# The last experts' outputs: scattered apart and combined in SBUF, or added into one sum in memory

## The edit

Two columns are now kept beside each sorted row: the number of the token's row in the output, the same for both of its experts, and its weight. ScalarE takes the tanh of half the gap of the two logits, and VectorE makes the weights of a group of four tiles from it; the rows are scattered after that. Before the ninth load of rows, SyncE stores x with the shared part into the buffer of sums. VectorE multiplies by the weight where it copied a tile's output, and GpSimd's scatter adds into the buffer of sums, each one after the one before it has landed, the first after x has been stored. At the end SyncE and ScalarE each copy one half of the sums from memory to the output, and the loads, the weights and the weighted sums behind the loop are gone.

```diff
-        self.slots = [nc.dram_tensor(f"slot_rows{n}", (SLOTS, ROW), F32, kind="Internal").ap() for n in range(2)]
+        self.slots = [nc.dram_tensor(f"slot_rows{n}", (SLOTS, width), F32, kind="Internal").ap()
+                      for n, width in enumerate((ROW, WEIGHTED_ROW))]
...
-        def load_outputs(engine, k):
-
-            for s in range(LANES):
-                engine.wait_ge(out_stored[s], 16 * len(range(s, SLOT_TILES, LANES)))
-            for q in range(PAIRS):
-                at = (k * NT + q * PAIR) * P
-                engine.dma_start(got[:, q * PAIR:(q + 1) * PAIR, k, :],
-                                 outputs_d[at:at + WIDE, :].rearrange("(t p) d -> p t d", p=P)).then_inc(got_loaded[q], 16)
+        def store_result(engine, half):
+
+            for lane in range(LANES):
+                engine.wait_ge(out_stored[lane], 16 * len(range(lane, SLOT_TILES, LANES)))
+            at = part(half, PAIRS // 2 * WIDE)
+            engine.dma_start(core.out[at, :], sums_d[at, :]).then_inc(x_stored, 16)
...
             for n in range(SLOT_TILES):
                 s = n % ROW_LANES
+                if n == ROW_LANES:
+                    for q in range(PAIRS):
+                        sp.wait_ge(shared_y_added, q + 1)
+                        sp.dma_start(sums_d[part(q, WIDE), :].rearrange("(t p) d -> p t d", p=P),
+                                     x[:, part(q, PAIR), :]).then_inc(sums_stored, 16)
...
-            load_outputs(sp, 0)
-            for q in range(PAIRS):
-                sp.wait_ge(combined, K * PAIR * (q + 1))
-                sp.dma_start(core.out[q * WIDE:(q + 1) * WIDE, :].rearrange("(t p) d -> p t d", p=P),
-                             x[:, q * PAIR:(q + 1) * PAIR, :]).then_inc(x_stored, 16)
-            sp.wait_ge(x_stored, 16 * PAIRS)
+            store_result(sp, 0)
+            sp.wait_ge(x_stored, 32)
...
+            def bend_gaps(i):
+                act.wait_ge(gaps_ready, i + 1)
+                act.activation(gap[:, :], gap[:, :], ACT.Tanh, scale=0.5).then_inc(gaps_bent, 1)
...
             for i in range(PAIRS):
                 if i:
                     copy_heads(i - 1, 1)
+                if i >= 2:
+                    bend_gaps(i - 2)
...
             copy_heads(last, 1)
+            bend_gaps(last - 1)
             act.preload_act_table(ACT.Silu)
...
             shared_gate(1)
+            bend_gaps(last)
...
+            def weigh(i):
+                vec.wait_ge(gaps_bent, i + 1)
+                for k in range(K):
+                    vec.tensor_scalar(xn_all[:, k, part(i, PAIR), D + 1], gap[:, :], k - 0.5, 0.5, ALU.mult,
+                                      ALU.add).then_inc(weights_ready, 1)
...
             shared_multiply(0)
+            weigh(last)
             place(last)
...
-                    vec.tensor_copy(y[:, lane, :], bank[OUT][:, 0:D]).then_inc(out_copied, 1)
+                    vec.tensor_scalar(y[:, lane, :], bank[OUT][:, 0:D], row[:, (n - 2) % ROW_LANES, D + 1:D + 2], None,
+                                      ALU.mult).then_inc(out_copied, 1)
 
             unrolled_tiles(SLOT_TILES, step)
-            make_weights()
-            for t in range(NT):
-                if t % PAIR == 0:
-                    vec.wait_ge(got_loaded[t // PAIR], 16 * K)
-                for k in range(K):
-                    if k:
-                        vec.wait_ge(combined, K * t + k)
-                    vec.scalar_tensor_tensor(out=x[:, t, :], in0=got[:, t, k, :], scalar=weight[:, t, k:k + 1],
-                                             in1=x[:, t, :], op0=ALU.mult, op1=ALU.add).then_inc(combined, 1)
...
+                    pool.wait_ge(weights_ready, 2 * i + 2)
...
             for n in range(SLOT_TILES):
                 lane = n % LANES
                 pool.wait_ge(out_copied, n + 1)
-                pool.indirect_dma_start(out=outputs_d, out_offset=bass.IndirectOffsetOnAxis(
+                if n:
+                    pool.wait_ge(out_stored[(n - 1) % LANES], lane_count(n - 1, (n - 1) % LANES))
+                else:
+                    pool.wait_ge(sums_stored, 16 * PAIRS)
+                pool.indirect_dma_start(out=sums_d, out_offset=bass.IndirectOffsetOnAxis(
                     ap=row[:, n % ROW_LANES, D:D + 1].bitcast(U32), axis=0),
-                    in_=y[:, lane, :], in_offset=None).then_inc(out_stored[lane], 16)
+                    in_=y[:, lane, :], in_offset=None, compute_op=ALU.add).then_inc(out_stored[lane], 16)
```

More of the change, by code:

```diff
@@ L43 @@
 ROW = D + 1
+WEIGHTED_ROW = ROW + 1
 F0, F1, FS = 176, 512, 128
@@ L1609, in attention_and_experts_layer @@
     w, ff, tables = core.xat, core.ffn[1], core.moe_tables
-    rows_d, outputs_d = core.slots[1], core.outputs[1]
+    rows_d, sums_d = core.slots[1], core.outputs[1]
     chunks = F1 // P
@@ L1640, in attention_and_experts_layer @@
         updT = sb("updT", [P, 2, 2 * S])
-        xn_all = sb("xn_all", [P, K, NT, ROW])
+        xn_all = sb("xn_all", [P, K, NT, WEIGHTED_ROW])
         rxT = sb("rxT", [P, PAIRS, WIDE])
@@ L1652, in attention_and_experts_layer @@
         ones_b = sb("ones_b", [P, P], BF16)
-        soft = sb("soft", [P, NT, E + 1])
-        denom = sb("denom", [P, NT])
-        weight = sb("weight", [P, NT, K])
+        gap = sb("gap", [P, PAIR])
         in_tile = sb("in_tile", [P, E, PAIR])
@@ L1678, in attention_and_experts_layer @@
         y = xn
-        row = kT[:, :, :, :].rearrange("p i g t -> p (i g t)")[:, 0:ROW_LANES * ROW].rearrange("p (n c) -> p n c", c=ROW)
+        row = kT[:, :, :, :].rearrange("p i g t -> p (i g t)")[:, 0:ROW_LANES * WEIGHTED_ROW].rearrange("p (n c) -> p n c", c=WEIGHTED_ROW)
         loop = prob[:, :, :, :, :].rearrange("p s h a t -> p (s h a t)")
@@ L1683, in attention_and_experts_layer @@
                                   for n in range(4))
-        got = loop[:, 8 * WIDE:16 * WIDE].rearrange("p (t k d) -> p t k d", t=NT, k=K)
-        blank = loop[:, 8 * WIDE:8 * WIDE + BLANK * ROW].rearrange("p (n c) -> p n c", c=ROW)
+        blank = loop[:, 8 * WIDE:8 * WIDE + BLANK * WEIGHTED_ROW].rearrange("p (n c) -> p n c", c=WEIGHTED_ROW)
         mask_loaded = sem("mask_loaded")
@@ L1731, in attention_and_experts_layer @@
         gaps_ready = sem("gaps_ready")
-        soft_ready = sem("soft_ready")
+        gaps_bent = sem("gaps_bent")
+        weights_ready = sem("weights_ready")
         rows_placed = core.rows_placed[1]
@@ L1754, in attention_and_experts_layer @@
         out_stored = core.out_stored[1]
-        got_loaded = [sem(f"got_loaded{q}") for q in range(PAIRS)]
-        combined = sem("combined")
+        sums_stored = sem("sums_stored")
         x_stored = sem("x_stored")
@@ L1793, in _ @@
             sp.wait_ge(heads_ready, 2 * PAIRS)
-            sp.dma_start(blank, core.arg["blank"].bitcast(F32).rearrange("p (n c) -> p n c", c=ROW)).then_inc(blank_loaded, 16)
+            sp.dma_start(blank, core.arg["weighted_blank"].bitcast(F32).rearrange("p (n c) -> p n c", c=WEIGHTED_ROW)).then_inc(blank_loaded, 16)
             sp.wait_ge(blank_loaded, 16)
@@ L2226, in step @@
                     copy_h(n - 1)
-                if n == SLOT_TILES:
-                    act.wait_ge(gaps_ready, 1)
-                    act.activation(soft[:, :, :], soft[:, :, :], ACT.Exp).then_inc(soft_ready, 1)
             copy_row(0)
             unrolled_tiles(SLOT_TILES, step)
-            load_outputs(act, 1)
+            store_result(act, 1)
         @block.vector
@@ L2301, in pick @@
                                                     in1=among, op0=ALU.mult, op1=ALU.add))
+                wait_tiles(vec, weights_ready, 2 * i)
+                vec.tensor_tensor(gap[:, :], best[:, tokens, 1], best[:, tokens, 0], ALU.subtract).then_inc(gaps_ready, 1)
                 vec.tensor_tensor(picked_b[:, :, :], onehot[:, :, 0, :], onehot[:, :, 1, :], ALU.add).then_inc(picks_ready, 1)
@@ L2398, in _ @@
                 if i >= 2:
+                    weigh(i - 2)
                     place(i - 2)
@@ L2418, in _ @@
             last = PAIRS - 1
+            weigh(last - 1)
             place(last - 1)
@@ L2438, in _ @@
             shared_multiply(3)
-            find_gaps()
             add_shared(3)
@@ L2480, in _ @@
             core.wait_loaded(pool, "ffn0")
-            pool.tensor_copy(xn_all[:, :, :, D].bitcast(U32), core.output_rows[:, :].rearrange("p (k t) -> p k t", k=K)
+            pool.tensor_copy(xn_all[:, :, :, D].bitcast(U32), core.output_rows[:, 0:NT].unsqueeze(1).to_broadcast([P, K, NT])
                              ).then_inc(rows_named, 1)
@@ L2563, in constants @@
     c["blank"] = blank.reshape(P, -1)
+    c["weighted_blank"] = np.concatenate([blank, np.zeros((P, BLANK, 1), np.uint32)], 2).reshape(P, -1)
     row = p % HEAD_ROWS
```

## The computation

```python
logits = xn @ router_w
probs = jax.nn.softmax(logits, axis=-1)
topv, topi = jax.lax.top_k(probs, K)                     # K = 2
topv = topv / jnp.sum(topv, axis=-1, keepdims=True)
comb = jnp.sum(jax.nn.one_hot(topi, E, dtype=xn.dtype) * topv[..., None], axis=1)
out = jnp.zeros_like(xf)
for e in range(E):                                       # E = 8
    out = out + comb[:, e:e + 1] * _swiglu(xn, gate_up_w[e], down_w[e])
out = out + _swiglu(xn, shared_gate_up_w, shared_down_w)
...
x = x + _L1_ffn_ref(...)
```

## Where the time went without the edit

| | |
|---|---|
| median of 3 runs | 764.7 us (762.49 to 768.9) |
| profiled execution: its own time | 765.34 us |
| its span | 763.2 us |
| PE / DVE / ACT / POOL busy, share of the span | 75% / 52% / 37% / 24% |
| PE busy, and granted clock, from 640 to 720 us | 100%, 1.00 |
| PE busy from 750 to 763 us | 0% |
| POOL, scatter of outputs (L2496) | 39 times, 960 ns each |
| DVE, weighted sums (L2468), last 14 us | 32 times, 350 ns each |

### Its profile

How to read it: one execution, slowest core, us unless ns; L and a number is a source line. 1 busy time by engine, 2 the same in 40 slices (tenths; PEclk the granted TensorE clock), 3 DMA queues, 4 the chain that set the end, 5 groups by cost and what they waited for, 6 DMA issues and landing times. The chain is left out here.

```text
span 763.2 us, 11265 instructions
## 1 busy us (share of the span) xinstructions
PE 573.9 (75%) x3412; PEld 423.0 (55%) x3412; DVE 394.4 (52%) x1224; ACT 281.2 (37%) x653; POOL 180.2 (24%) x176
## 2 busy tenths in 40 slices
PE   3695979874562899607874899999996589999980
PEld 1454758463451788505663457676774356666660
DVE  4662837866644233285334335573745635555545
ACT  1625291643420456300000324626163035555540
POOL 1210110523216356401113100021214403333330
PEclk9766585975655799957897769999899779999995
DMA  8900000200002222238301000010003211111106
GB/s 259 251 2 1 0 1 1 87 18 11 18 7 77 64 78 84 70 90 304 133 1 42 28 1 29 1 42 15 19 12 104 56 31 43 42 44 43 42 28 168
DMA packets 44897, 44.81 MB, mean 59 GB/s; under 512 B 8126, under 2 KB 39889, under 8 KB 44113
## 3 DMA queue, kind: packets, MB, share of 16 engines
q1 hardware_dynamic: 34761, 31.08, 13.4%
q0 software_dynamic: 4544, 9.35, 3.8%
q10 hardware_dynamic: 5536, 3.68, 1.7%
HBM read 31.71 MB, written 12.38 MB: 58 GB/s over the span
## 5 line engine op out<-in xcount | busy, mean ns | idle before, releaser
L2490 POOL DMA_INDIRECT slot_rows<-xat_xn_all,xat_slot_i x32 | 30.8, 964 | 155.1 <-DVE xat_slot_i L2321 146.6
L2496 POOL DMA_INDIRECT outputs<-xat_xn,xat_kT x39 | 37.5, 960 | 97.8 <-DVE xat_xn L2458 97.8
L2137 ACT ACTIVATE xat_prob<-psum 128x512 f32<-128x512 f32 x64 | 32.8, 602 | 58.0 <-PE psum L1900 58.0
L1370 POOL DMA_INDIRECT outputs<-first_o,first_power x39 | 37.9, 971 | 36.0 <-DVE first_o L1303 36.0
L2251 DVE TENSOR_REDUCE conv_idft<-psum 128x4 f32<-128x1024 f32 x32 | 37.7, 1212 | 15.5 <-PE psum L1869 15.1
L2447 DVE TENSOR_SCALAR xat_prob<-psum 128x512 f32<-128x512 f32 x39 | 27.0, 692 | 30.3 <-PE psum L2069 30.3
L1344 POOL DMA_INDIRECT slot_rows<-first_xn_all,first_slot_i x32 | 31.5, 985 | 46.1 <-ACT first_xn_all L955 30.1
L2083 PE MATMUL psum<-ffn_down,xat_prob 128*128 x312 | 41.4, 276 | 0.7 <-DVE xat_xn L2458 0.6
L2069 PE MATMUL psum<-ffn_up,xat_rowT 128*128 x78 | 41.9, 620 | 0.0
L2213 ACT ACTIVATE xat_prob<-xat_prob 128x512 f32<-128x512 f32 x39 | 24.6, 631 | 46.2 <-DVE xat_prob L2447 46.2
L2452 DVE TENSOR_TENSOR xat_prob<-xat_prob,psum 128x512 f32<-128x512 f32 x39 | 26.8, 688 | 27.5 <-ACT xat_prob L2213 26.5
(11 more groups left out here) (398 smaller groups left out, 1406.9 us busy)
## 6 DMA issues: line engine op xcount, KB each, us to landing
ffn_up<-in_ffn_up SPq DMA_DIRECT2D x1, 4096.0 KB, 13.2
first_power<-slot_rows SPq DMA_DIRECT2D x39, 64.5 KB, 1.8
xat_kT<-slot_rows SPq DMA_DIRECT2D x39, 64.5 KB, 1.8
dep_ctx<-in_ctx SPq DMA_DIRECT2D x1, 2048.0 KB
ffn_down<-in_ffn_down SPq DMA_DIRECT2D x1, 2048.0 KB, 16.7
conv_dft<-in_ctxT SPq DMA_DIRECT2D x4, 512.0 KB, 3.6
ffn_up<-in_ffn_up SPq DMA_DIRECT2D x1, 1408.0 KB
x<-in_x SPq DMA_DIRECT2D x4, 256.0 KB, 6.6
```

What stands on the lines that cost most here:

```text
L1370: pool.indirect_dma_start(out=outputs_d, out_offset=bass.IndirectOffsetOnAxis(ap=row[:, n % ROW_LANES, D:D + 1].bitcast(U32), axis=0), in_ ...
L2137: act.activation(prob[:, s, hd, :, :], bank[RING[n % 4]].rearrange("p (a t) -> p a t", a=2), ACT.Exp, scale=XD ** -0.5).then_inc(probs_rea ...
L2490: pool.indirect_dma_start(out=rows_d, out_offset=bass.IndirectOffsetOnAxis(ap=slot_i[:, k, t:t + 1], axis=0), in_=xn_all[:, k, t, :], in_o ...
L2496: pool.indirect_dma_start(out=outputs_d, out_offset=bass.IndirectOffsetOnAxis(ap=row[:, n % ROW_LANES, D:D + 1].bitcast(U32), axis=0), in_ ...
```

## Timing with the edit

The edit cost 2.9% of the run time.

The changed kernel took 792.45 us in the median of 4 runs (783.47 to 796.82), the kernel before 766.8 us in the same comparison. The ratio is 1.029, with a 95% interval of 1.0164 to 1.0415: 2.9% slower. The profiled execution took 783.47 us, with a span of 781.7 us. It is the quickest of the four, and it was quicker in stages that the change does not touch: the first scatter of the first mixture of experts started at 139.6 us, against 147.6 us before, with the same code up to there. So the two traces are compared from the first scatter of outputs on, not from zero.

The account below looks back on a forecast made before the run. TensorE was taken to pace the loop at 3.16 us per tile. About 11 us off the tail, less 1 to 2 us for the weights, gave a net gain of about 9.5 us and 756 us, range 750 to 790.

Parts of the forecast that it names:

- the size of that cycle: Each scatter waiting for the one before in the expert loop: 2.5 us plain plus the addition, expected just within 3.16 us.
- wake-up: In the loop, from one scatter's landing to the start of the next on GpSimd: about 0.3 us.
- The addition: In each output scatter, reading the destination as well: 0.3 to 1.2 us more, hidden if under 0.66 us.
- The price per step: In the loop, every tenth of a microsecond of addition above 0.66 us costs 38 x 0.1 = 3.8 us.
- The end: Tail from the last scatter: 19.9 us becomes 8.0 us plus about 0.6 us for accumulating, losing about 11 us.
- The copy from memory to memory: At the kernel's end, 1 MB on two queues, estimated at 5.5 us.
- The weights: Made before the last rows are placed: short operations, two handovers, perhaps a table load, adding 1 to 2 us.
- The store of x before the loop: Ahead of the expert loop, expected to hide behind the first tiles.
- The way to slower: In the loop: addition 1.2 us, cycle 3.7 us, loop grows 20 us, about 776 us; slower by over 1%: 0.35.

## Afterwards

### Why the prediction was wrong

It forecast 756 us, in a range of 750 to 790 us, and the kernel took 792.45 us. The main cause: every scatter adds into memory and waits for the one before it to land. That cycle is 4.04 us (121.3 us for the 30 steps from 647.20 to 768.52 us in the chain), longer than the 3.16 us that TensorE needs for a tile, so the 39 tiles run at the scatters' pace. Neither half of it does this alone: with the wait kept and a plain write in place of the addition (the sums are then missing) the kernel took 759.6 us, with the addition kept and the wait gone (each expert adding into rows of its own) 753.5 us, and with both 790.95 us even on separate rows. The kernel before took 766.8 us beside the changed kernel and 763.93 us beside these three.

- **The step that failed is the size of that cycle.** The prediction saw the cycle and its threshold, and put it "just within the tile": 2.2 us to land, about 0.3 us of wake-up, and an addition of under 0.66 us. The wake-up, from a landing to the next start on GpSimd, measured 0.73 us. The trace of the kernel before shows GpSimd starting a scatter after either time. A scatter of outputs, with one thing to wait for, starts 0.27 us after VectorE's copy; the first scatter of a group of token rows, behind a second wait that stands as an instruction of its own (POOLq), starts 0.77 us after the VectorE operation that released it. The changed kernel puts such a second wait before each scatter (a POOLq instruction 38 times), so the longer row was the one to take. A plain scatter with the wait has a cycle of 2.97 us, not 2.5 us, which leaves 0.19 us for the addition and not 0.66 us. This term carried the time out of the range: with 0.3 us of wake-up and the measured 1.1 us for the addition, the sum gives 2.5 + 1.1 = 3.6 us and about 773 us, slower than before but inside the range. The two rows of the kernel before:

```profile
740.98 0.30 DVE xat_xn L2458
741.28 0.27 issue
741.55 0.96 POOL outputs L2496
...
598.18 0.18 DVE xat_slot_i L2321
...
598.39 0.02 POOLq L2488
598.40 0.73 issue
599.13 0.96 POOL slot_rows L2490
```

- **The addition, the other term of that cycle, costs 1.1 us per scatter**, inside the 0.3 to 1.2 us that the prediction allowed, but above where it placed its likeliest case. Of it 0.59 us is GpSimd making descriptors (0.96 us, now 1.55 us), and about 0.5 us passes between the descriptors and the landing (2.2 - 0.96 = 1.3 us, now 3.3 - 1.55 = 1.75 us). The queue's packets say the same: 142 plain scatters made 4544 packets, 32 each, and with 39 of them adding it was 8912, so (8912 - 4544) / 39 = 112 more for each. The Trainium skill, "Collectives: The Full Stack", in the section on the bandwidth ceiling, says of the add in a reduce-scatter, which the DMA engines make, that it "needs two source reads" and so twice the read descriptors of a copy. The trace has more work per scatter too, but no factor of two: 1.5 times the time of a plain one to its landing, and 4.5 times its packets. The bytes that the profile counts show no second read: 30.69 MB read from memory in the changed kernel, and 30.69 MB with the plain write and the wait kept.
- **The price per step was right, but for 3 us.** The prediction asked 3.8 us for each tenth of a microsecond over the tile. The cycle is 0.88 us over, 38 x 0.88 = 33 us. The loop grew by 36.5 us; the rest is at its end, where the last two scatters had followed at 1.9 and 1.7 us and now keep the cycle too.
- **The end was right.** 8.6 us from the last scatter was forecast with the addition, 9.3 us came, where it had been 19.9 us. The copy from memory to memory, 512 KB on each of two queues, landed in 4.1 and 5.3 us (5.5 us estimated). The shorter end is worth 10.6 us, and it shows once the loop keeps its pace: with the addition kept and the wait gone, 753.5 us against 763.93 us.
- **The weights cost almost nothing**, where 1 to 2 us had been set down. The tanh of the last group took 0.21 us, with no table load beside it, under a VectorE operation that was there anyhow. From the first of ScalarE's last normalisations to the first scatter of the last rows it is 12.27 us after (580.85 to 593.12) and 12.06 us before (587.07 to 599.13).
- **The store of x before the loop was hidden**, as forecast: its four parts landed in 2.8 us in the median, and the first scatter of outputs was released by VectorE.
- The way to slower that the prediction named was the right one, with too short a cycle: 3.7 us and 776 us, with the same low wake-up in it. With 0.73 us for that it gives 4.1 us and about 792 us, past the upper end of the range. By how little the time passes that end is chance: 2.5 us, when the kernel before took 766.8 us in this comparison and 764.7 us when the forecast was made. The Trainium skill, "DMA: Bandwidth & Descriptors", in its rules for kernel authors, says that an accumulate reads its destination and writes it later, and that one has to wait for the earlier DMA's semaphore. No run here leaves that wait out where rows are shared; the price of the rule is what these runs show.

### What to carry to other kernels

An addition inside a DMA moves work off an engine, but where each addition has to wait for the one before, because successive ones may meet in a row, it turns independent transfers into a chain. Its cycle is descriptors, flight and wake-up together, and it must fit within the time of one step; here it was 1.55 + 1.75 + 0.7 = 4.0 us against a step of 3.16 us. Take the wake-up from a row where the same engine starts the same operation behind as many waits, or leave 0.7 us for it. Price what is removed at the end of the kernel and the cycle in the loop separately: here 10.6 us are won once, and 0.88 us are paid at each of 38 steps.

### What the runs showed of the hardware that was not expected

- A scatter on GpSimd started 0.27 us after what it waited for where that was its only wait, and 0.73 to 0.77 us after it where a second wait stood before it as an instruction of its own, whether a landing released it (695.11 to 695.84 us after the change) or VectorE (598.36 to 599.13 us before it). Scatters that wait for nothing are 0.30 us apart. No run changes the order or the number of the waits, so it is open whether the separate wait is the cause. If it is and the landing could be waited for in 0.27 us, the cycle would be an estimated 3.3 + 0.3 = 3.6 us, still over 3.16 us.
- An adding scatter of 128 rows of 512 bytes keeps GpSimd for 1.55 us where a plain one keeps it for 0.96 us, and makes 144 packets instead of 32. The sizes on GpSimd's queue say which: a plain one moves its 64 KB in 16 packets of 4096 bytes, an adding one in 128 packets of 512 bytes, one for each row (39 x 128 = 4992 packets of 512 bytes in the changed kernel, none in the kernel before); both have 16 packets of 4 bytes besides.
- A chain with a slack of 0.19 us per step takes long to recover: where plain scatters wait for each other, five late landings between 636 and 711 us kept the row behind its pace up to the end of the loop, with most starts 2.97 to 3.1 us apart and GpSimd released by the DMA 34 times out of 39, while TensorE was never short of work from 660 to 740 us.
